# Expert blocks of 256 rows in place of 512 in a fused vision-transformer and mixture-of-experts kernel

### What does this kernel compute?

```python
# x: (64, 197, 128); W1: (8, 128, 512); W2: (8, 512, 128), all float32
h = layernorm(x) * ln_g + ln_b
logits = h @ w_r.T + b_r                       # (tokens, 8)
topk_vals, topk_idx = top_k(logits, 2)
gates = softmax(topk_vals)
hf = h.reshape(B * T, d)
hid = gelu(einsum('nd,edf->nef', hf, W1) + b1)  # exact gelu
expert_stack = einsum('nef,efd->ned', hid, W2) + b2
gathered = take_along_axis(expert_stack, idx_flat[:, :, None], axis=1)
mixed = sum(gathered * gates_flat[:, :, None], axis=1)
return x + mixed                               # then a last layernorm
```

### Which lines change?

A block has 256 slots, so that there are 106 blocks, and BC, the number of 128-row pieces of a block, is 2 instead of 4. The number of blocks follows from the sum of the slots and a partial block for each expert. The three loads and the store of SyncE are issued for each block as before; the weights are as large as before, the list, the gathered rows and the store half as large. The banks of PSUM and the buffers are cut to the new sizes.

```diff
-BLK = 512
+BLK = 256
 BC = BLK // 128
...
-        ey = [x[:, (EC + 1) * BLK:(EC + 2) * BLK].rearrange("p (c n) -> p c n", c=BC) for x in ptw]
+        ey = [x[:, 2560:2560 + BC * D].rearrange("p (c n) -> p c n", c=BC) for x in ptw]
...
-        turn_bank, hid_bank, y_bank = scores, scoresT + misc[1:3], [misc[3], misc[0]]
+        turn_bank, hid_bank, y_bank = [x[:, 0:BLK] for x in scores], [x[:, 0:BLK] for x in scoresT + misc[1:3]], [misc[3], misc[0]]
...
-                dve.tensor_tensor(ey[k % 2], y_bank[k % 2][:, :].rearrange("p (c n) -> p c n", c=BC),
+                dve.tensor_tensor(ey[k % 2], y_bank[k % 2][:, 0:BC * D].rearrange("p (c n) -> p c n", c=BC),
                                   eb2[k % 2][:, None, :].to_broadcast([128, BC, D]), ALU.add).then_inc(y_ready, 1)
```

### What did one profiled run look like?

One profiled execution on the slowest core, in us unless ns is written; L12 is line 12 of the kernel. 1 busy time (PEld: TensorE's weight loads), 2 busy tenths in 40 slices (PEclk: granted clock), 3 DMA queues, 4 the chain that ended last, 5 costly groups with the idle time before them and its releaser, 6 DMA issues.

```text
span 3580.0 us, 86152 instructions
## 1 busy us (share of the span) xinstructions
PE 3156.9 (88%) x32616; PEld 2601.4 (73%) x32616; DVE 2084.5 (58%) x6433; ACT 1690.3 (47%) x3358; POOL 983.9 (27%) x1075
## 2 busy tenths in 40 slices
PE   7999999999999999999999999999999769999000
PEld 5777777777777777777777777777777559998000
DVE  3566666666666666666666666666666344444455
ACT  2355555555555555555555555555554335544121
POOL 0111112211211122211122112111122145554776
PEclk8799999999999999999999999999999679999555
DMA  2000000000000000000000000000000036666333
GB/s 90 3 20 20 23 23 20 20 20 20 20 21 21 20 20 20 20 20 20 27 20 20 20 20 20 21 21 20 20 13 6 3 88 165 168 163 143 98 100 97
DMA packets 123305, 151.48 MB, mean 42 GB/s; under 512 B 34752, under 2 KB 85248, under 8 KB 122848
## 3 DMA queue, kind: packets, MB, share of 16 engines
q1 hardware_dynamic: 86832, 111.98, 10.9%
q0 software_dynamic: 21952, 28.29, 3.8%
q10 hardware_dynamic: 14192, 6.46, 0.6%
HBM read 111.37 MB, written 35.23 MB: 41 GB/s over the span
## 4 chain that ended last, share of the span: by engine, by line
PE 83%; DVE 6%; issue 4%; POOL 3%; DMA 3%; ACT 0%; POOLq 0%; SPq 0%; DVEq 0%; ACTq 0%
PE scoresT L964 19%; PE misc L932 10%; PE misc L1015 9%; PE misc L1053 8%; PE misc L1180 5%; PE misc L911 4%; PE misc L896 4%; PE misc L1065 4%; DVE nm L1287 3%; PE misc L1027 3%; PE misc L942 3%; PE misc L1000 2%; POOL ptw L707 2%; PE scoresT L1151 2%; PE misc L1151 2%
## 5 line engine op out<-in xcount | busy, mean ns | idle before, releaser
L1287 DVE TENSOR_REDUCE nm<-scores 99x4 f32<-99x788 f32 x768 | 751.5, 978 | 547.9 <-PE scores L953 546.3
L767 ACT ACTIVATE ptw<-scoresT 99x792 f32<-99x792 f32 x768 | 638.4, 831 | 500.4 <-PE scoresT L964 489.6
L964 PE MATMUL scoresT<-qs,ks 17*99 17x198 f32 x6144 | 752.0, 364 | 58.0 <-DVE qs L1296 45.3
L953 PE MATMUL scores<-ks,qs 17*99 17x198 f32 x6144 | 750.3, 364 | 0.0
L659 POOL TENSOR_TENSOR rn<-ms,minus_half 99x2 f32<-99x2 f32 (+1 forms) x384 | 307.6, 812 | 1474.1 <-DVE ms L1253 866.9
L964 PEld LDWEIGHTS scoresT<-qs,ks 17*99 17x99 f32 x6144 | 479.2, 168 | 203.7 <-issue 104.2
L668 POOL DMA_INDIRECT slot_token<-toku,slotu x256 | 256.8, 1003 | 847.2 <-DVE toku L1410 793.6
L953 PEld LDWEIGHTS scores<-ks,qs 17*99 17x99 f32 x6144 | 474.0, 168 | 0.6 <-issue 0.5
L932 PE MATMUL misc<-hT,wp 128*128 128x198 f32 x1536 | 406.6, 414 | 2.2 <-DVE hT L1273 1.2
L932 PEld LDWEIGHTS misc<-hT,wp 128*128 128x128 f32 x1536 | 322.1, 237 | 39.2 <-issue 29.7
L1015 PE MATMUL misc<-ptw,va 99*32 99x198 f32 (+1 forms) x6144 | 323.1, 353 | 5.2 <-issue 5.2
(11 more groups left out here) (164 smaller groups left out, 5111.1 us busy)
## 6 DMA issues: line engine op xcount, KB each, us to landing
imgs<-in_img SPq DMA_DIRECT2D x64, 594.0 KB, 3.8
wp<-in_experts SPq DMA_DIRECT2D x58, 320.0 KB
wp<-in_experts SPq DMA_DIRECT2D x59, 258.0 KB, 2.7
slot_rows<-ptw SPq DMA_DIRECT2D x58, 256.0 KB
stream_rows<-srows SPq DMA_DIRECT2D x64, 99.0 KB
out_rows<-ptw SPq DMA_DIRECT2D x197, 32.0 KB
ptw<-stream_rows ACTq DMA_DIRECT2D x98, 64.0 KB
slot_token<-toku,slotu POOLq DMA_INDIRECT x256
```

The lines of the kernel that those rows point to most:

```text
L767: act.activation(pt[m % 2][:, 2 * p:2 * p + 2, :, :], both_heads(scoresT_all), ACT.Exp, scale=SCALE).then_inc(exp_done, 1)
L953: mm = pe.matmul(scores[e][0:HT, k * TP:(k + 1) * TP], qs[s][r:r + HK, g, k * HT:(k + 1) * HT], ks[s][r:r + HK, g, :], start=True, stop=True)
L964: mm = pe.matmul(scoresT[e][0:HT, k * TP:(k + 1) * TP], ks[s][r:r + HK, g, k * HT:(k + 1) * HT], qs[s][r:r + HK, g, :], start=True, stop=True)
L1287: dve.tensor_reduce(nm[m % WIDE][:, :, p // 2, j:j + 2, 0].rearrange("p k e -> p e k"), both_heads(scores_all)[:, :, :, 0:T], AX.X, ALU.ma ...
```

### How fast was the old version?

| | |
|---|---|
| median of 3 runs | 3582.72 us (3575.54 to 3596.61) |
| profiled execution | 3582.19 us, its span 3580.0 us |
| TensorE busy | 3156.9 us (88%) |
| VectorE busy | 2084.5 us (58%) |
| ScalarE busy | 1690.3 us (47%) |
| GpSimd busy | 983.9 us (27%) |
| moved by DMA | 151.48 MB, mean 42 GB/s |

### What was expected?

SyncE's work per block was taken to bound the expert blocks: 106 blocks at about 5.0 us take 530 us, 137 more than 393, or 95 more if some gaps are waits; forecast 3710 us, between 3660 and 3830.

### What happened to the run time?

Change in run time: +2.9%.

The kernel with blocks of 256 rows takes 3687.91 us (median of 4 runs, 3685.09 to 3690.19), against 3582.99 us before in the same comparison: 105 us more, a ratio of 1.0288 with a 95% interval of [1.0256, 1.032]. It is slower.

A forecast was written before the change was run, and what follows sets the result against it.

The forecast's parts named there:

- The direction and the cause: Expert blocks: SyncE's work per block, hidden under TensorE at 512 rows, sets the pace at 256; slower, chance 0.93.
- 10.1 us for two blocks: SyncE's queue in the expert blocks: 5.6 + 4.5 us of its own instructions per two blocks, whatever their size.
- this allowance: SyncE's gaps: if the 1.35 and part of the 2.13 us are waits, a pair takes 9.2 us, the stage 488.
- the gap at the head of the loop: SyncE, from a store to the next list of tokens at the loop's head: 2.44 us, not halving with the block.
- The other store-to-list gap: SyncE, from a store to the next list of tokens in the loop's second half: 1.35 us.
- from the list to the weights: SyncE, from the issue of a token list to the weights' issue: 2.13 us, read as its own instructions.
- the two issues of weights up to the store: SyncE: two weight issues and the store take at least 1.06 us, three issues of about 0.33 with small gaps.
- The 34 us that were to be removed: TensorE in the expert blocks: fewer padded rows, 106 blocks at about 3.39 us cost 359 us instead of 393.
- The bytes of the weights: DMA in the expert blocks stays below the pace: 834 KB per block at 5.0 us is 167 GB/s, as now.
- The clock: TensorE, busy two thirds of the time, may drop to granted clock 0.50; a block then costs 6.8 us, the upward tail.

### Why was the prediction right, and where its sizes were off?

**The direction and the cause: right.** The kernel with blocks of 256 rows is slower by 105 us because SyncE, which issues the transfers, became the bound of the expert blocks. It was forecast that the work which SyncE does once per block, whatever its size, had been hidden under TensorE's 6.77 us per block of 512 rows and would show under 3.4 us per block of 256. SyncE reads three entries of the block map, computes addresses and issues four transfers per block; with 256 rows this takes 9.56 us for two blocks (mean from the first store of results to the last) without one wait in a stretch of 200 us. Two unused reads more per block left the kernel with 512 rows at 3584.64 us (3586.02 without them in the same comparison) and lengthened the one with 256 rows from 3688 to 3795 us (one run); one read less per pair of blocks gave 3663 us.

**The size: too large by about 0.6 us per pair of blocks.** The prediction took 10.1 us for two blocks from the gaps in SyncE's queue before, 137 us more for the stage, and placed the time at 3710 us on the assumption that part of the gaps might be waiting. They turned out not to be: without this allowance the sum gives 3720 us, so that 3710 came nearer to the measured 3688 by luck. The term that was off is the gap at the head of the loop, from the store of a block's results to the issue of the next token list: 2.44 us before and 1.79 us (3106.76 to 3108.55) after. In it sits the read of the list's first slot from the map, by line 606 (count, shortest/median/longest ns). Before:

```profile
L606 SPq TENSOR_LOAD <-work x1: 948/948/948, 3015.2 to 3015.2; - x1
```

and after:

```profile
L606 SPq TENSOR_LOAD <-work x1: 313/313/313, 3107.6 to 3107.6; - x1
```

These 0.64 us are nearly the whole of the 0.65. Over all passes of the loop this read took 0.85 us in the mean before and 0.42 after. The other store-to-list gap came out as read (1.36 us); from the list to the weights it took 2.12 and 1.91 us where 2.13 had been put twice, and the two issues of weights up to the store took 1.15 us, not 1.06. From the first store to the last the stage took 502.1 us against 389.3, 112.8 more; the first store came 7.7 us earlier, which leaves the 105.1 us.

**The 34 us that were to be removed: TensorE's own work, a third of it real, and never seen.** The prediction took TensorE's work as proportional to the rows, 3.39 us for a block of 256. Fewer padded rows (27,136 for 29,696) did cut the second layer's matmuls from 1856 to 1696. But TensorE stood idle for more than a fifth of the stage, so what it saved bought nothing. Its floor was also put too low: where it ran without a gap, in a kernel whose weights came from experts fixed in the program, a block of 256 rows took it 3.60 us (turning of the tokens 0.29, hidden layer 1.53, second layer 1.78), since 12 matmuls of 256 columns need more than half of the 2.76 us of 512. By this figure 106 blocks are an estimated 382 us against 393, and the saving that smaller blocks offer TensorE is 11 us and not 34.

**The bytes of the weights: right that they don't bind.** Loading weights 106 times instead of 58 raised the traffic of the stage from 165 to 178 GB/s only, because the blocks came more slowly than TensorE could take them. With 322 KB of weights per block transferred in place of 578 the kernel took 3688.55 us, the same. The list of waits names the weights' DMA as what VectorE waited for (91.6 of 200 us); that wait is real, but it lasts because the transfer is issued late. The Trainium skill, Perfetto Trace Analysis, section What "DMA-bound" means, names the issuing engine's sequencer as one of the things that a DMA-bound kernel can be bound on, its track solid with DMA slices. Here the queue was the bound, yet its DMA slices (list 0.34 us, weights twice 0.33, store 0.36) filled only 1.36 of 4.78 us per block; the rest was register instructions and the short gaps between them, and smaller transfers changed nothing.

**The clock: a fear that didn't come true.** The upper end of the range allowed for spells at a granted clock of 0.50. TensorE was busy 77.7 of 100 us and the clock stayed at 1.00, the upper of its two levels (2.4 GHz), through the middle of the stage (busy us of TensorE, its weight loads, VectorE, ScalarE and GpSimd, then granted clock, DMA share and GB/s):

```profile
3100.00:3200.00 100.00, 77.74 (x630) 72.65 (x630) 52.36 (x125) 44.83 (x105) 40.06 (x42) 1.00 0.60 178
```

**What the prediction didn't see: a second limit right behind the first.** It had only TensorE's 3.4 us per block as the pace once SyncE is out of the way. With the experts fixed in the program, which takes four reads and the address arithmetic from each pair, the time was 3627 us, still 1.1% above the kernel with 512 rows. There the loop of gather, turning of the tokens, split, copy of the next list, next gather needed 8.4 us for two blocks. Only when, in addition, 44% of the weights' bytes were left out did it come to 3592 us. So 61 of the 105 us go away with the map's reads of the experts and their address arithmetic; a further 34 go away with the weights' bytes, once SyncE no longer hides them. That these 34 run through the gather is likely and not shown by itself: TensorE's wait for gathered tokens fell from 20.9 to 7.2 us in 200 with them. The remaining 10 us or so were not taken apart.

### What carries over to other kernels?

Before making a block smaller, add up what each queue does once per block whatever its size, the issuing queue with its register reads, address arithmetic and issues above all, and compare the sum with the time of the smaller block; the profile's page doesn't count that queue as busy, so its timeline has to be read. A queue that has stopped waiting is the first suspect, however many engines seem to wait for its transfers: the test is to take away or add one of its instructions, and to cut the bytes without cutting the issues. Read a period over the whole stage, and not from one pass of the loop: here single passes lay between 9.42 and 9.89 us in the middle of the stage. And when the first bound is gone, look at the loops that run through a doubled buffer, whose latency must fit into two blocks.

### What did the runs show of the hardware?

A read of one number from SBUF into a register of SyncE cost about 0.55 us with its bounds check and what lies between the instructions. The gap that held it shrank from 1.91 to 1.36 us without it, and two more made the same gap 1.11 us longer; by the time of the kernel it comes to a little less, 107 us for 208 reads, 0.51 us each. The read itself has a median of 274 ns:

```profile
L582 SPq TENSOR_LOAD <-work x126: 262/274/468, 2950.2 to 3248.4; - x126
```

The Trainium skill, DMA: Bandwidth & Descriptors, section Latency and other measured facts, gives `tensor_load` a floor of about 600 ns. The trace here shows less for the instruction alone, down to 262 ns, and 0.55 us only with its surroundings; the measurement decides.

Not expected was that the same kind of read took much longer in the kernel before where it fetches a list's first slot (line 606). In 300 us of the stage, before and then after:

```profile
L606 SPq TENSOR_LOAD <-work x44: 271/572/967, 2953.9 to 3245.3; - x44
```

```profile
L606 SPq TENSOR_LOAD <-work x62: 271/278/608, 2953.9 to 3246.5; - x62
```

The median of before lies between two groups: the slow reads are the first read of each pass of the loop (0.93 us in the median before, 0.42 after, over the whole stage), while the same read in the second half of the pass took at most 0.29 us in both kernels. What holds up the first read of a pass was not tried.
